# Moving the last two sets of e to ScalarE and Pool, and reordering the start of a graph kernel

### Which function is being tuned?

```python
# x: 5120 x 64, adj: 5120 x 5120, all f32
h = relu(layernorm(x))
u = par_u[0] * par_u[1] * (diag_u[:, None] * h[:2048] @ W_u) + h[:2048]
i = par_i[0] * par_i[1] * (diag_i[:, None] * h[2048:] @ W_i) + h[2048:]
e = concatenate([u, i])
g = adj.T @ e                 # "gather"
h2 = adj @ g                  # "scatter"
out = x + layernorm(h2) * ln_gamma + ln_beta + h
```

### What does the change do?

- The second operand of e for the sets 4 and 5 (the last two) is made elsewhere: ScalarE copies the product with W out of PSUM in two copies per set, and Pool multiplies by the coefficient and adds h. VectorE keeps the sets 0 to 3. The coefficients lie tile by tile for that.
- The order on ScalarE, VectorE and TensorE changes at the start: coefficients first, the second set's transposes ahead of the first weights, the first group's gather in one piece, and more constant matmuls in all (9 + 6 in place of 7 + 5), now into another bank.
- VectorE turns the eighth group of panel 0 in two halves, one ahead of g's turn and one behind it.
- One group of panel 1 in place of two is gathered ahead of the first scatter steps.

```diff
@@ -28,7 +28,9 @@
 
 PRE = [(8, 4), (12, 4), (16, 8), (24, 8), (32, 8), (0, 8)]
 X_LOADS = [(8, 8), (16, 16), (32, 8), (0, 8)]
-WARM = 7
+WARM = 9
+
+E_DVE = 4
 EPS = 1e-5
 
 
@@ -222,7 +228,7 @@
                 load(0, g)
             for g in order(1):
                 if g == order(1)[-1]:
-                    sp.wait_ge(e_ok, n_pre)
+                    sp.wait_ge(eP_ok, n_pre - E_DVE)
                 load(1, g)
             for k in range(2, panels):
                 for g in order(k):
@@ -266,7 +272,21 @@
                                               g_turn[quad(2 * c + 1), :].rearrange("p (s i) -> p s i", i=Q)
                                               ).then_inc(gP_ok, 1)
 
+            def pre_e(g):
+                t, size = PRE[g]
+                rows = e_sb[:, t:t + size, :]
+                pool.wait_ge(coef_ok, 1)
+                pool.wait_ge(hwc_ok, 2 * (g - E_DVE + 1))
+                nc.gpsimd.tensor_tensor(rows, rows, coef[:, t:t + size].unsqueeze(2).broadcast_to([P, size, d]),
+                                        ALU.mult).then_inc(eP_step, 1)
+                pool.wait_ge(eP_step, g - E_DVE + 1)
+                pool.wait_ge(h_ok, g + 1)
+                nc.gpsimd.tensor_tensor(rows, rows, h_sb[:, t:t + size, :], ALU.add).then_inc(eP_ok, 1)
+
             pool.wait_ge(cen2_ok, 1)
+            for g in range(E_DVE, n_pre):
+                pre_e(g)
+            pool.wait_ge(eP_ok, n_pre - E_DVE)
             spread_g(0)
             pool.wait_ge(gP_ok, G_COPIES)
 
@@ -326,16 +346,32 @@
                 nc.scalar.copy(hT1[:, g % 2, 0:PRE[g][1] // 2, :],
                                hT1_ps[g % 2][:, 0:PRE[g][1] // 2, :]).then_inc(hT1_ok, 1)
 
+            def pre_hw(g):
+                t, size = PRE[g]
+                act.wait_ge(hw_done, g + 1)
+                for c in range(2):
+                    nc.scalar.copy(e_sb[:, t + c:t + size:2, :], e_ps[g % 2][c][:, 0:size // 2, :]).then_inc(hwc_ok, 1)
+
             pre_sd(0)
             pre_sd(1)
             pre_relu(0)
-            for g in range(2, n_pre):
-                pre_sd(g)
-                pre_copy(g - 2)
-                pre_relu(g - 1)
-            pre_copy(n_pre - 2)
-            pre_relu(n_pre - 1)
-            pre_copy(n_pre - 1)
+            pre_relu(1)
+            pre_sd(2)
+            pre_copy(0)
+            pre_copy(1)
+            pre_sd(3)
+            pre_relu(2)
+            pre_copy(2)
+            pre_relu(3)
+            pre_sd(4)
+            pre_sd(5)
+            pre_copy(3)
+            pre_relu(4)
+            pre_copy(4)
+            pre_relu(5)
+            pre_hw(4)
+            pre_copy(5)
+            pre_hw(5)
 
             def spread_g(k):
                 act.wait_ge(g_turned, k + 1)
@@ -426,7 +462,8 @@
 
             def pre_coef():
                 dve.wait_ge(coef_done, 1)
-                nc.vector.tensor_copy(coef[:], coef_ps).then_inc(coef_ok, 1)
+                nc.vector.tensor_copy(coef[:].rearrange("p (s u) -> p s u", u=SUB),
+                                      coef_ps.rearrange("p u s -> p s u")).then_inc(coef_ok, 1)
 
             def pre_e(g):
                 dve.wait_ge(coef_ok, 1)
@@ -435,14 +472,24 @@
                 for t in range(PRE[g][1]):
                     at = PRE[g][0] + t
                     i = nc.vector.scalar_tensor_tensor(out=e_sb[:, at, :], in0=e_ps[g % 2][t % 2][:, t // 2, :],
-                                                       scalar=coef[:, at % SUB, at // SUB:at // SUB + 1],
+                                                       scalar=coef[:, at:at + 1],
                                                        in1=h_sb[:, at, :], op0=ALU.mult, op1=ALU.add)
-                i.then_inc(e_ok, 1)
+                i.then_inc(eV_ok, 1)
 
             def turn(k, g):
                 dve.wait_ge(p1_done, groups * k + order(k).index(g) + 1)
                 a = nat[:, k % 2, GROUP * g:GROUP * (g + 1), :].rearrange("p t j -> p (t j)")
                 nc.vector.transpose(a, a).then_inc(turned, 1)
+
+            def turn_part(k, g, part):
+
+                if part == 0:
+                    dve.wait_ge(p1_done, groups * k + order(k).index(g) + 1)
+                t = GROUP * g + GROUP // 2 * part
+                a = nat[:, k % 2, t:t + GROUP // 2, :].rearrange("p t j -> p (t j)")
+                i = nc.vector.transpose(a, a)
+                if part:
+                    i.then_inc(turned, 1)
 
             def turn_g(k):
                 dve.wait_ge(p1_done, groups * (k + 1))
@@ -458,31 +505,28 @@
             pre_stats(1)
             pre_scale(0)
             pre_diag()
+            pre_scale(1)
             pre_stats(2)
-            pre_scale(1)
             pre_stats(3)
             pre_scale(2)
             pre_coef()
             pre_e(0)
+            pre_e(1)
+            pre_scale(3)
             pre_stats(4)
-            pre_scale(3)
-            pre_e(1)
             pre_stats(5)
+            pre_e(2)
             pre_scale(4)
-            pre_e(2)
-            pre_scale(5)
             first = order(0)
             turn(0, first[0])
             pre_e(3)
-            turn(0, first[1])
-            pre_e(4)
-            for g in first[2:4]:
+            pre_scale(5)
+            for g in first[1:7]:
                 turn(0, g)
-            pre_e(5)
-            for g in first[4:7]:
-                turn(0, g)
+            turn_part(0, first[7], 0)
             turn_g(0)
-            for g in first[7:]:
+            turn_part(0, first[7], 1)
+            for g in first[8:]:
                 turn(0, g)
             for k in range(1, panels):
 
@@ -598,7 +642,7 @@
                 if g == 0:
                     pe.wait_ge(wts_in, 16 * 4)
                 if g >= 2:
-                    pe.wait_ge(e_ok, g - 1)
+                    pe.wait_ge(eV_ok, g - 1)
                 pe.wait_ge(hT1_ok, g + 1)
                 side = 0 if PRE[g][0] < user_tiles else 1
                 for t in range(PRE[g][1]):
@@ -682,53 +726,55 @@
 
             def keep_clock(times):
                 for _ in range(times):
-                    nc.tensor.matmul(bank[3][:, WH:W], ones[:, 0:P], ones, start=True, stop=True)
+                    nc.tensor.matmul(bank[6][:, WH:W], ones[:, 0:P], ones, start=True, stop=True)
 
             pe.wait_ge(ones_ok, 1)
             keep_clock(WARM)
             pe.wait_ge(ident_ok, 1)
             first = order(0)
+            pre_coef()
+            keep_clock(1)
             pre_transpose(0)
-            keep_clock(4)
-            pre_weights(0)
-            pre_coef()
+            keep_clock(2)
             pre_transpose(1)
             keep_clock(1)
+            pre_weights(0)
             pre_weights(1)
-
-            pe.wait_ge(e_ok, 1)
+            keep_clock(2)
+
+            pe.wait_ge(eV_ok, 1)
             gather(0, first[0], 0)
+            gather(0, first[0], 1)
             pre_transpose(2)
-            gather(0, first[0], 1)
+            pe.wait_ge(eV_ok, 2)
+            gather(0, first[1], 0)
             pre_weights(2)
-            pe.wait_ge(e_ok, 2)
-            gather(0, first[1], 0)
             pre_transpose(3)
             gather(0, first[1], 1)
+            pe.wait_ge(eV_ok, 3)
+            gather(0, first[2], 0)
             pre_weights(3)
-            pe.wait_ge(e_ok, 3)
-            gather(0, first[2], 0)
+            gather(0, first[2], 1)
             pre_transpose(4)
-            gather(0, first[2], 1)
+            gather(0, first[3], 0)
             pre_weights(4)
-            gather(0, first[3], 0)
+            gather(0, first[3], 1)
+            pe.wait_ge(eV_ok, 4)
+            gather(0, first[4], 0)
             pre_transpose(5)
-            gather(0, first[3], 1)
+            gather(0, first[4], 1)
             pre_weights(5)
-            pe.wait_ge(e_ok, 4)
-            gather(0, first[4])
             gather(0, first[5])
-            pe.wait_ge(e_ok, 5)
+            pe.wait_ge(eP_ok, 1)
             for g in first[6:8]:
                 gather(0, g)
-            pe.wait_ge(e_ok, 6)
+            pe.wait_ge(eP_ok, 2)
             for g in first[8:]:
                 gather(0, g)
-            for g in order(1)[0:2]:
-                gather(1, g)
+            gather(1, order(1)[0])
             for s in range(0, 8):
                 main_step(0, s)
-            for g in order(1)[2:5]:
+            for g in order(1)[1:5]:
                 gather(1, g)
             for s in range(8, 12):
                 main_step(0, s)
```

More of the change, by code:

```diff
@@ L85, in gnn_kernel @@
         diag = sb("diag", [groups, GROUP * P])
-        coef = sb("coef", [P, SUB, groups])
+        coef = sb("coef", [P, tiles])
         par = sb("par", [groups, 2])
@@ L155, in gnn_kernel @@
         hw_done = sem("hw_done")
-        e_ok = sem("e_ok")
+        eV_ok = sem("eV_ok")
+        hwc_ok = sem("hwc_ok")
+        eP_step = sem("eP_step")
+        eP_ok = sem("eP_ok")
         y_step = sem("y_step")
```

### Where does the old version spend its time?

The page is one execution under the profiler, slowest core; times in us unless marked ns, Lnnn a source line. Parts: engine busy times, 40 slices in busy tenths (PEclk is TensorE's granted clock), DMA queues, the critical chain, the costliest instruction groups (busy, mean ns, idle before and its releaser), DMA issues.

```text
span 387.9 us, 12629 instructions
## 1 busy us (share of the span) xinstructions
PE 376.1 (97%) x5904; PEld 225.0 (58%) x5904; DVE 263.3 (68%) x295; ACT 58.6 (15%) x157; POOL 50.8 (13%) x107
## 2 busy tenths in 40 slices
PE   8899999999999999999999999999999999999992
PEld 6566556556645645564565556456645655565881
DVE  5899997505972991597099439906970993498276
ACT  4870300300030030003002000300030030003122
POOL 3000301790030030003002000300030030003001
PEclk9999999999999999999999999999999999999997
DMA  8999994499949957991998499489919975970012
GB/s 276 387 387 387 387 387 115 142 388 387 376 141 390 386 187 272 387 387 51 385 387 308 152 388 387 162 307 386 380 55 393 386 270 197 387 286 3 3 51 90
DMA packets 55787, 108.43 MB, mean 280 GB/s; under 512 B 1870, under 2 KB 4494, under 8 KB 55736
## 3 DMA queue, kind: packets, MB, share of 16 engines
q1 hardware_dynamic: 55232, 107.22, 75.8%
q0 software_dynamic: 192, 0.13, 0.3%
q10 hardware_dynamic: 312, 0.28, 0.2%
HBM read 106.32 MB, written 1.31 MB: 277 GB/s over the span
## 4 chain that ended last, share of the span: by engine, by line
PE 86%; DMA 5%; ACT 4%; SPq 3%; DVE 1%; issue 1%
PE bank L618 39%; PE bank L627 31%; PE bank L633 8%; DMA nat<-in_adj 4%; PE bank L752 4%; ACT h_sb L318 3%; SPq L217 3%; DMA x_sb<-in_x 1%; PE bank L593 1%; PE bank L795 1%; PE bank L785 1%; PE bank L685 0%; PE bank L606 0%; DVE nat L548 0%; DVE st L406 0%
## 5 line engine op out<-in xcount | busy, mean ns | idle before, releaser
L445 DVE STREAM_TRANSPOSE nat<-nat 128x2048 f32<-128x2048 f32 x100 | 221.8, 2276 | 103.0 <-PE bank L618 103.0
L618 PE MATMUL bank<-nat,e_sb 128*64 128x256 f32 x1600 | 177.2, 380 | 0.2 <-DMA nat<-in_adj 0.2
L618 PEld LDWEIGHTS bank<-nat,e_sb 128*64 128x64 f32 x1600 | 113.0, 137 | 64.4 <-issue 8.4
L627 PE MATMUL bank<-nat,g_rep 32*64 32x512 f32 x2304 | 140.7, 590 | 0.0
L627 PEld LDWEIGHTS bank<-nat,g_rep 32*64 32x64 f32 x2304 | 52.5, 131 | 49.2 <-issue 45.2
L346 ACT COPY g_rep<-g_turn 32x256 f32<-32x256 f32 x80 | 32.2, 402 | 294.1 <-DVE g_turn L452 292.4
L265 POOL COPY g_rep<-g_turn 32x256 f32<-32x256 f32 x80 | 31.7, 396 | 281.0 <-DVE g_turn L452 274.7
L633 PE MATMUL bank<-nat,g_rep 32*64 32x256 f32 x1280 | 47.3, 374 | 0.2 <-issue 0.2
L633 PEld LDWEIGHTS bank<-nat,g_rep 32*64 32x64 f32 x1280 | 29.5, 132 | 29.0 <-issue 27.0
L752 PE MATMUL bank<-nat,g_rep 32*64 32x256 f32 x512 | 14.3, 375 | 0.0
L318 ACT ACTIVATE h_sb<-x_sb,nb,rs 128x64 f32<-128x64 f32 x40 | 13.9, 430 | 0.0
(11 more groups left out here) (52 smaller groups left out, 59.5 us busy)
## 6 DMA issues: line engine op xcount, KB each, us to landing
nat<-in_adj SPq DMA_DIRECT2D x100, 1024.0 KB, 14.3
result<-nat SPq DMA_DIRECT2D x4, 256.0 KB, 2.5
x_sb<-in_x SPq DMA_DIRECT2D x3, 256.0 KB, 5.1
x_sb<-in_x SPq DMA_DIRECT2D x1, 512.0 KB, 4.8
result<-nat ACTq DMA_DIRECT2D x1, 256.0 KB, 2.2
wts<-in_L_gnn_W_u POOLq DMA_DIRECT2D x2, 16.0 KB, 4.4
wts<-in_L_gnn_W_i POOLq DMA_DIRECT2D x2, 16.0 KB, 4.7
gam<-in_L_gnn_ln_gamma POOLq DMA_DIRECT2D x1, 32.0 KB, 2.9
```

Source lines behind the costliest of these rows:

```text
L445: nc.vector.transpose(a, a).then_inc(turned, 1)
L618: i = nc.tensor.matmul(acc1[k % 2][half(c), :], e_sb[:, t, :], nat[:, k % 2, t, WH * c:WH * (c + 1)], start=(k < 2 and t == GROUP * order( ...
L627: return nc.tensor.matmul(h_main[q][half(c), :], g_rep[quad(q), k % 2, i, :], a, start=(k == 0 and i == 0), stop=False, tile_position=(Q * ...
```

### How long did it take before?

| | before |
|---|---|
| median of 3 runs | 390.3 us (388.89 to 390.53) |
| the profiled execution: its own time, its span | 390.05 us, 387.9 us |
| PE busy | 376.1 us (97%) |
| DVE, ACT, POOL busy | 263.3, 58.6, 50.8 us |
| chain that ended last | PE 86%, DMA 5%, ACT 4%, SPq 3%, DVE 1%, issue 1% |
| mean granted TensorE clock | 0.993 |
| HBM traffic over the span | 277 GB/s |

### What happened to the run time?

The kernel needs nearly the same time, 0.41% more.

| | before | after |
|---|---|---|
| median | 390.49 us (22 runs, 388.89 to 392.41) | 391.84 us (22 runs, 389.92 to 394.72) |
| ratio of after to before, with its 95% interval | | 1.0041 (1.0025 to 1.0057) |
| profiled execution: own time, span | 390.05, 387.9 us | 391.31, 389.2 us |
| mean granted TensorE clock | 0.993 | 0.996 |

What follows compares the result with a forecast made beforehand. TensorE, busy 97% of the span and almost never idle from 29.58 us, was taken as the bound. Gaining 1.6 us at the start and losing 0.9 us at the switch left 0.7 us: 389.4 us, range 387.9 to 390.8.

Steps and rivals of the forecast that it cites:

- The start: Before the unbroken TensorE stretch: last weights end near 29.65 us with five groups gathered, before 29.5 us with four; 1.6 us gained.
- The wait at the fourth set's transposes: At the start, these transposes now stand before the second half of a gather group, so TensorE waits about 1.4 us.
- The idle time at the switch to scatter: Near 40 us, one group covers only 1.75 us; Pool's first four copies end later, so TensorE idles about 0.9 us.
- The net lead: Gain at the start less idle time at the switch: 1.6 - 0.9 = 0.7 us, perhaps 1 us.
- Moving the last two sets of e: VectorE freed of two pieces of 1.58 us, off the path; Pool's two passes of 1.28 us per set ready in time.
- The step that failed: From 29.58 us on TensorE works through gathers and scatters with almost no idle time, so how early that stretch starts counts.
- The strongest way to the other side: ScalarE and Pool sets late, or TensorE waits at fourth and fifth sets' transposes, plus switch idle: 391.3 us; slower given 0.10.

### Why was the prediction wrong?

- **The main cause.** The change added three constant matmuls, 12 instructions, to the head of TensorE's program. Its instructions come by DMA in blocks of 16 KB, and in the scatter of panel 1, where TensorE is ready for a new block before it has landed, it goes on past a block's border (every 256 instructions) 1.2 to 1.6 us after the landing. The 12 instructions moved the borders to worse places: behind the last border of that scatter stood 73 of TensorE's records in place of 61, and they took 2.72 us in place of 1.90 us, in all three traces with 12 more, whether the order of work was old or new. Shown by times: the old kernel with nothing changed but three more constant matmuls took 391.85 us, 1.0046 times the old kernel (1.0024 to 1.0068), the same as the whole change (1.0041, 1.0025 to 1.0057). The changed kernel with 24 instructions taken out of the constant matmuls, its order of work and its constant columns kept, measured 1.0003 (0.9976 to 1.0031). With 12 taken out it measured 1.0025 (1.0001 to 1.0049), which tells it apart neither from the changed kernel nor from a full recovery.
- **The start** was forecast to gain 1.6 us (five groups gathered by 29.65 us in place of four by 29.5 us). It did: five groups by 29.73 us. The wait at the fourth set's transposes, forecast at 1.4 us, was 1.28 us.
- **The idle time at the switch to scatter** was forecast at 0.9 us. It measured 0.82 us, and Pool's copy of g ended it, as forecast. The net lead, forecast at 0.7 us, was 0.69 us at 71 us.
- **Moving the last two sets of e** to ScalarE and Pool was forecast as off the path. It was: Pool's two passes took 1.04 and 1.27 us per set, and TensorE waited for neither.
- **The step that failed** is the one under the whole sum: that from 29.58 us on TensorE works with almost no idle time, so that the lead reaches the end whole. With it the sum put the three added constant matmuls at nothing, and in the old kernel these alone cost 1.66 us (391.85 against 390.19 us). In the scatter of panel 1 the steps that mix main and low rows use up 256 instructions in 5.2 us, while a round of fetching took 6.41 us there with the adjacency loads running: 3.87 us until the fetch started, 1.05 us of transfer, 1.49 us until the first instruction. The changed kernel came to that stretch 0.69 us early and needed 18.47 us for it, where the old one needed 17.44 us. Of these 1.03 us, 0.21 us were lost up to the last border and 0.82 us behind it. From there on the changed kernel took 292.34 us against 291.38 us, and two stands at borders in the last two scatter stretches, 0.45 us each, are nearly all of that. Together 1.03 + 0.96 - 0.69 = 1.30 us, the difference of the two spans (389.2 and 387.9 us).
- **What the profile hides.** The old kernel is held at the same borders. The chain shows 1.03 us of "issue" in the changed kernel and none in the old one, but the old one passed that border 0.48 us later, with single matmuls running ahead of it, which count as busy.
- **Why a lead is worth so little there:** whoever comes to a border early waits for the same fetch. The stretch from 71 us up to panel 2 cost every variant of the changed kernel 0.3 to 1.9 us more than the old kernel in its trace, also those with the old number of instructions.
- **The strongest way to the other side** was put at 391.3 us, near what came, but for another reason: sets of e that come late. None did.
- The Trainium skill, in "Runtime: NRT & Kernel Launch", section "Instruction fetch mechanics", has the sequencer fetch 16 KiB blocks of 256 instructions by its own DMA queue while it runs the current one. The traces agree: 46 packets of 16 KB, gaps at places that are multiples of 256 records apart. The Trainium skill calls the cost of a border there mostly hidden; in these traces it is hidden in the gathers, which take 17.42 us for 160 matmul records, and not in the scatter, where the chain showed stands of up to 1.15 us. The measurement decides here.

What stays open: how far a start that comes later or earlier moves the waiting time of the fetch behind the adjacency loads (3.6 to 4.8 us at the two last borders of panel 1's scatter), and so the 0.3 to 1.9 us of that stretch; why the stands at the end come in one trace with 12 more instructions, in part in another and not in the third; and whether the idle 0.8 us at the switch reach the end, since the changed kernel with two groups gathered ahead of the scatter measured 1.0016 (0.9996 to 1.0037) but showed the stands in panel 1's scatter in its trace. The ratio of that run leaves room for a cost of the order of work beside that of the borders.

### What carries over to other kernels?

Where a stretch of short matmuls runs through 256 instructions (each f32 matmul is four) faster than a fetch round takes, 6.4 us here with loads running, a wait for "issue" can be instruction fetch, and a lead won ahead of it need not be a gain. Hold the wait against the landings of the instruction queue's packets, and hold the kernel before against them too: matmuls that run singly count as busy. Count the instructions that an edit adds ahead of such a stretch, filler matmuls too, and compare variants at the same count or at several; or take instructions out by fewer, wider matmuls, which brought this kernel from 1.0041 to 1.0003, no gain over the kernel before. A busy share of 97% doesn't mean that TensorE's own work is the limit everywhere.

### What did the runs show of the hardware?

- Three constant matmuls, twelve instructions, at the head of a program of 11,900 cost 0.46% of the time (0.24 to 0.68%), 391.85 us where the kernel before had 390.19 us beside it.
- The first nine constant matmuls, started at the same 1.17 us, took 5.55 us in one trace and 6.65 us in another. The granted clock rose to the full 2.4 GHz at 4.04 us in the first and at 6.26 us in the second, so the start itself varies by about a microsecond from run to run.
- A late block can leave TensorE slow without a gap: ahead of the border at 87.29 us the old kernel started two matmul records in 0.86 us, where eight start every 0.43 us otherwise.
- Small constant matmuls were no good filler. With 24 of 64 columns TensorE was on them until 11.6 us and the full clock came at 17.25 us; 9 of 256 columns ended at 6.72 us, with the full clock from 4.04 us.
- With 6 constant matmuls in place of 9, the granted clock fell from 2.4 to 1.2 GHz for part of the stretch from 16 to 24 us (mean 0.79), after TensorE had stood for 1.10 us at 5.7 us and 1.28 us at 16.4 us; with 9 it stood 0.39 us at 6.7 us and 1.28 us at 16.7 us and kept 1.00.
